# Row and column scores of the first attention issued alternately on disjoint strips, and y copied out of PSUM

**Profiler page.** One profiled execution on the slowest core, in us unless ns is written; L12 is line 12 of the kernel. 1 busy time (PEld: TensorE's weight loads), 2 busy tenths in 40 slices (PEclk: granted clock), 3 DMA queues, 4 the chain that ended last, 5 costly groups with the idle time before them and its releaser, 6 DMA issues.

```text
span 1502.9 us, 28566 instructions
## 1 busy us (share of the span) xinstructions
PE 1410.2 (94%) x9030; PEld 973.0 (65%) x9030; DVE 1029.8 (69%) x3977; ACT 1094.9 (73%) x2706; POOL 426.9 (28%) x525
## 2 busy tenths in 40 slices
PE   4989998999799999999999999999979999999994
PEld 3655555655466666666666666666668777877783
DVE  4655656565277777677777776767636888888886
ACT  2566756666488888888888888988757777877772
POOL 1111111110043333333333333333412332333323
PEclk9976858675699999999999999999989999999998
DMA  2000000001100000000000000000032111211200
GB/s 64 3 2 3 3 2 3 3 2 33 41 9 9 7 7 0 7 7 7 7 7 7 0 7 7 7 7 0 1 52 64 44 55 50 56 48 47 55 29 14
DMA packets 26625, 29.18 MB, mean 19 GB/s; under 512 B 2044, under 2 KB 16950, under 8 KB 26550
## 3 DMA queue, kind: packets, MB, share of 16 engines
q1 hardware_dynamic: 26550, 28.22, 6.8%
HBM read 25.46 MB, written 2.23 MB: 18 GB/s over the span
## 4 chain that ended last, share of the span: by engine, by line
PE 85%; DVE 6%; ACT 5%; issue 2%; POOL 1%; DMA 0%; POOLq 0%; SPq 0%; DVEq 0%; ACTq 0%
PE twin L831 10%; PE twin L842 9%; PE bank L706 8%; PE bank L736 7%; PE twin L726 7%; PE bank L587 6%; PE bank L696 5%; PE twin L749 4%; PE twin L687 4%; PE twin L717 4%; PE twin L688 4%; PE twin L550 4%; PE twin L715 4%; PE twin L536 3%; PE bank L516 2%
## 5 line engine op out<-in xcount | busy, mean ns | idle before, releaser
L389 POOL TENSOR_TENSOR shared<-shared,rblk 128x384 f32<-128x384 f32 x256 | 211.8, 827 | 439.9 <-DVE rblk L1282 439.9
L1149 DVE TENSOR_REDUCE nm<-twin 128x4 f32<-128x1024 f32 x128 | 156.7, 1224 | 130.9 <-PE twin L536 128.8
L1083 ACT ACTIVATE twin<-twin,vcols 128x512 f32<-128x512 f32 x256 | 171.5, 670 | 85.0 <-PE twin L831 82.6
L1371 DVE TENSOR_TENSOR hid_lo<-twin,hid_hi 128x512 fp32r<-128x512 f32 x256 | 166.3, 686 | 65.8 <-ACT hid_hi L1090 60.0
L1287 DVE COPY shared<-twin 128x384 f32<-128x384 f32 x256 | 142.2, 555 | 34.9 <-PE twin L726 34.9
L411 POOL TENSOR_TENSOR khat<-khat,rr 128x512 f32<-128x512 f32 x56 | 72.7, 1298 | 264.8 <-DVE rr L1388 264.8
L1090 ACT CAST hid_hi<-twin 128x512 fp32r<-128x512 f32 x256 | 147.8, 615 | 0.0
L936 ACT ACTIVATE hTres<-twin 128x1024 f32<-128x1024 f32 x128 | 130.6, 1023 | 16.8 <-PE twin L550 14.8
L706 PE MATMUL bank<-sq,blockones 128*128 128x512 f32 x256 | 135.0, 609 | 2.1 <-ACT sq L999 2.0
L726 PE MATMUL twin<-ident,shared 128*128 128x128 f32 x768 | 133.4, 283 | 3.2 <-POOL shared L389 1.8
L1018 ACT ACTIVATE shared<-shared,nmax 128x256 f32<-128x256 f32 x256 | 127.4, 498 | 0.0
(11 more groups left out here) (162 smaller groups left out, 3195.2 us busy)
## 6 DMA issues: line engine op xcount, KB each, us to landing
work<-gates_t SPq DMA_DIRECT2D x64, 256.0 KB, 3.3
fin<-in_L_ffn_w SPq DMA_DIRECT2D x16, 256.0 KB, 2.7
xres<-in_L_attn_x SPq DMA_DIRECT2D x4, 512.0 KB, 5.9
out<-fin SPq DMA_DIRECT2D x8, 256.0 KB, 2.2
stk<-nmT SPq DMA_DIRECT2D x64, 8.0 KB
wqkvo<-in_L_ffn_Wq SPq DMA_DIRECT2D x1, 512.0 KB, 3.9
wqkvo<-in_L_ffn_Wk SPq DMA_DIRECT2D x1, 512.0 KB, 4.7
wqkvo<-in_L_ffn_Wv SPq DMA_DIRECT2D x1, 512.0 KB, 5.3
```

Source lines behind the costliest of these rows:

```text
L389: nc.gpsimd.tensor_tensor(pr, pr, rblk[:, p % 2, t, :].unsqueeze(2).broadcast_to([P, 3, P]), ALU.mult).then_inc(b_pn, 1)
L1083: nc.scalar.activation(HB[c][:, :], HB[c][:, :], ACT.Gelu_apprx_tanh, bias=vcols[:, b1_at:b1_at + 1], scale=1.0).then_inc(c_gelu, 1)
L1149: nc.vector.tensor_reduce(dst, SR[:, :].rearrange("p (t i s) -> p t i s", t=2, i=ST), X_AXIS, ALU.max, negate=True).then_inc(a_max, 1)
L1371: nc.vector.tensor_tensor(hid_lo[:, s % 2, c, :], HB[c][:, :], hid_hi[:, s % 2, c, :].bitcast(F32), ALU.subtract).then_inc(c_lo, 1)
```

**Timings so far.**

| what | value |
|---|---|
| time, median of three | 1502.16 us (1501.22 to 1506.15) |
| profiled execution's own time, its span | 1504.67 us, 1502.9 us |
| busy share of the span: PE, PEld, DVE, ACT, POOL | 94%, 65%, 69%, 73%, 28% |
| chain that ended last: PE, DVE, ACT | 85%, 6%, 5% |
| mean granted clock | 0.926 |
| L1149, the maximum of the row scores, DVE | x128, mean 1224 ns, 156.7 us busy |
| L936, the exponential of the column scores, ACT | x128, mean 1023 ns, 130.6 us busy |

**Task.**

```python
def reference(x, w_qkv, w_out, ...):                 # x is (16, 256, 128) float32
    x = x + layernorm(attn1(layernorm(x)))           # first attention: 16 heads of 8, softmax over 256 keys
    x = x + layernorm(ffn(layernorm(x)))             # second attention (16 heads of 64, causal) and 8 experts
    return x

def attn1(x, w_qkv, w_out):
    q, k, v = einsum('bse,ef->bsf', x, w_qkv) ...    # B=16, S=256, E=128, H=16, D=8
    scores = einsum('bhsd,bhtd->bhst', q, k) / sqrt(8)
    out = einsum('bhst,bhtd->bhsd', softmax(scores), v)
    return einsum('bse,ef->bsf', out, w_out)
```

**Change tried.** It replaces the separate row and column scores by one function that issues two column products, two row products, two column products and two row products. The rows are those of the pair after the one that the columns are of, so the four products in a group of four lie on four different strips. The rows of the first pair are issued ahead of the loop. ACT copies the projected output y out of PSUM into `tmp`; DVE takes its statistics from there, and POOL instead of ACT normalizes it, one batch later. Most of the smaller work moves to other steps of the loop, and the waits follow it.

```diff
...
+            def a_norm_y(n):
+                pool.wait_ge(a_rstd[2], n + 1)
+                for i in range(ST):
+                    last = nc.gpsimd.tensor_scalar(tmp[:, ST + i, :], tmp[:, ST + i, :], mv3[:, 2, i, 0:1], rstd3[:, 2, i:i + 1],
+                                                   ALU.subtract, ALU.mult)
+                last.then_inc(a_yn, 1)
...
             for b in range(-1, NB):
+                if b >= 2:
+                    a_norm_y(b - 2)
+                    a_add_y(b - 2)
                 if b + 1 < NB:
                     a_max_parts(b + 1, 0)
                 if b + 3 < NB:
                     a_norm_x(b + 3)
-                if b >= 1:
-                    a_add_y(b - 1)
                 if b + 1 < NB:
                     a_max_parts(b + 1, 1)
+            for n in (NB - 2, NB - 1):
+                a_norm_y(n)
+                if n < NB - 1:
+                    a_add_y(n)
             a_add_y(NB - 1)
...
             def a_turn_x(n):
                 pe.wait_ge(a_xh, n + 1)
-                if n >= 1:
-                    pe.wait_ge(a_parts, n)
+                if n == 1:
+                    pe.wait_ge(a_parts, 1)
+                if n >= 2:
+                    pe.wait_ge(a_v, n - 1)
                 if n >= 4:
-                    pe.wait_ge(a_yn, n - 3)
...
-            def a_rows(n, k):
-                pe.wait_ge(a_exp, turn_of[n, "s", k // 4] + 1)
-                if n * NP + k >= 1:
-                    pe.wait_ge(a_max, n * NP + k)
-                for i in range(ST):
-                    for t in range(2):
-                        j = 2 * (k % 2) + t
-                        last = nc.tensor.matmul(SR[:, t * 512 + i * S:t * 512 + (i + 1) * S],
-                                                head(n % NBUF, 0, k // 2, j, SROWS, i * P, P),
-                                                head(n % NBUF, 1, k // 2, j, SROWS, 0, S), start=True, stop=True)
-                last.then_inc(a_s, 1)
-
-            def a_columns(n, k):
-                u = turn_of[n, "c", k]
-                if k % 4 == 0:
-                    pe.wait_ge(a_mr[k // 4], 32 * (n + 1))
-                if u >= 2:
-                    pe.wait_ge(a_exp, u - 1)
-                for i in range(ST):
-                    for t in range(2):
-                        j = 2 * (k % 2) + t
-                        last = nc.tensor.matmul(ST2[u % 2][:, t * 512 + i * S:t * 512 + (i + 1) * S],
-                                                head(n % NBUF, 1, k // 2, j, MROWS, i * P, P),
-                                                head(n % NBUF, 0, k // 2, j, MROWS, 0, S), start=True, stop=True)
-                last.then_inc(a_st, 1)
+            def row_product(r, i, t):
+                n, k = r // NP, r % NP
+                j = 2 * (k % 2) + t
+                return nc.tensor.matmul(SR[:, t * 512 + i * S:t * 512 + (i + 1) * S],
+                                        head(n % NBUF, 0, k // 2, j, SROWS, i * P, P),
+                                        head(n % NBUF, 1, k // 2, j, SROWS, 0, S), start=True, stop=True)
+
+            def column_product(n, k, i, t):
+                j = 2 * (k % 2) + t
+                return nc.tensor.matmul(ST2[turn_of[n, "c", k] % 2][:, t * 512 + i * S:t * 512 + (i + 1) * S],
+                                        head(n % NBUF, 1, k // 2, j, MROWS, i * P, P),
+                                        head(n % NBUF, 0, k // 2, j, MROWS, 0, S), start=True, stop=True)
+
+            def a_scores(b, k, r):
+                columns, rows = b >= 0, r < NB * NP
+                if columns:
+                    u = turn_of[b, "c", k]
+                    if k % 4 == 0:
+                        pe.wait_ge(a_mr[k // 4], 32 * (b + 1))
+                    if u >= 2:
+                        pe.wait_ge(a_exp, u - 1)
+                if rows:
+                    pe.wait_ge(a_exp, turn_of[r // NP, "s", r % NP // 4] + 1)
+                    if r >= 1:
+                        pe.wait_ge(a_max, r)
+                for i in range(ST):
+                    if columns:
+                        for t in range(2):
+                            last = column_product(b, k, i, t)
+                        if i == ST - 1:
+                            last.then_inc(a_st, 1)
+                    if rows:
+                        for t in range(2):
+                            last = row_product(r, i, t)
+                        if i == ST - 1:
+                            last.then_inc(a_s, 1)
...
             def a_turn_max(n, half):
                 pe.wait_ge(a_nmp, 2 * n + half + 1)
+                values_done = n * NG if half else (n - 1) * NG + 2
+                if values_done > 0:
+                    pe.wait_ge(a_og, values_done)
+                    pe.wait_ge(a_onat, values_done - 1)
...
-                pe.wait_ge(a_nmT, min(2 * NB, 2 * n + (2, 3, 3, 4)[g]))
+                pe.wait_ge(a_nmT, min(2 * n + 2 + g // 2, 2 * NB))
...
             for half in range(2):
                 a_strips(0, half)
+            a_project_qk(1)
+            a_scores(-1, NP - 1, 0)
             for b in range(-1, NB):
                 for k in range(NP):
-                    if b >= 0:
-                        a_columns(b, k)
-                    if b + 1 < NB:
-                        a_rows(b + 1, k)
+                    a_scores(b, k, (b + 1) * NP + k + 1)
+                    if k == 0 and b >= 1:
+                        a_values(b - 1, 3)
+                    if k >= 2 and k % 2 == 0 and b >= 0:
+                        a_values(b, (k - 2) // 2)
+                    if k == 1 and b >= 1:
+                        a_turn_outputs(b - 1, 3)
+                    if k >= 3 and k % 2 == 1 and b >= 0:
+                        a_turn_outputs(b, (k - 3) // 2)
+                    if k == 1 and b >= 0:
+                        a_turn_max(b, 1)
+                    if k == 5 and b + 1 < NB:
+                        a_turn_max(b + 1, 0)
                     if k in (3, 5) and b + 2 < NB:
                         a_strips(b + 2, (k - 3) // 2)
-                    if k == 0:
-                        if b >= 1:
-                            a_turn_outputs(b - 1, 2)
-                        if b >= 0:
-                            a_turn_max(b, 1)
-                        if b + 2 < NB:
-                            a_project_qk(b + 2)
-                    if k == 1 and b >= 1:
-                        a_values(b - 1, 3)
-                    if k == 2:
-                        if b >= 1:
-                            a_turn_outputs(b - 1, 3)
-                        if b + 1 < NB:
-                            a_project_v(b + 1)
+                    if k == 1 and b + 1 < NB:
+                        a_project_v(b + 1)
+                    if k == 2 and b >= 1:
+                        a_turn_onat(b - 1)
                     if k == 3 and b >= 1:
-                        a_turn_onat(b - 1)
-                    if k == 4:
-                        if b >= 0:
-                            a_turn_outputs(b, 0)
-                        if b + 1 < NB:
-                            a_turn_max(b + 1, 0)
-                        if b >= 1:
-                            a_project_out(b - 1)
-                    if k == 6 and b >= 0:
-                        a_turn_outputs(b, 1)
+                        a_project_out(b - 1)
+                    if k == 5 and b + 3 < NB:
+                        a_turn_x(b + 3)
                     if k == 7 and b + 3 < NB:
-                        a_turn_x(b + 3)
-                    if k >= 3 and k % 2 == 1 and b >= 0:
-                        a_values(b, (k - 3) // 2)
-            a_turn_outputs(NB - 1, 2)
+                        a_project_qk(b + 3)
...
-            def a_norm_y(n):
-                act.wait_ge(a_nb, n + 1)
+            def a_load_y(n):
+                act.wait_ge(a_y, n + 1)
                 if n >= 1:
                     act.wait_ge(a_ydone, n)
-                for i in range(ST):
-                    last = nc.scalar.activation(tmp[:, ST + i, :], Y1[:, i * P:(i + 1) * P], ACT.Identity,
-                                                bias=ynb[:, i:i + 1], scale=rstd3[:, 2, i:i + 1])
-                last.then_inc(a_yn, 1)
+                nc.scalar.copy(tmp[:, ST:2 * ST, :], Y1.rearrange("p (i d) -> p i d", i=ST)).then_inc(a_yc, 1)
 
...
             for b in range(-1, NB):
                 for k in range(NP):
-                    if k == 7 and b >= 1:
-                        a_norm_y(b - 1)
+                    if k == 3 and b >= 1:
+                        a_turned_out(b - 1)
+                    if k == 6 and b + 3 < NB:
+                        a_load_x(b + 3)
                     if b >= 0:
                         a_exp_of(b, k)
-                    if k == 0 and b + 2 < NB:
-                        a_high_parts(b + 2)
-                    if k == 1 and b >= 1:
-                        a_group_output((b - 1) * NG + 4)
-                    if k == 2 and b + 1 < NB:
```

(132 more changed lines are left out.)

**Outcome.** With the change the kernel takes 1416.41 us (median of four, 1407.92 to 1423.10) against 1503.62 us before. Ratios here leave out slow runs, those over 1.5% above the fastest of their kernel, so a ratio can differ a little from that of two medians.

A forecast was written before the change was run, and what follows sets the result against it. The prediction took the first stage to be bound by PE, most plainly at the half clock. About 55 half-clock steps giving 22 us and some 73 others giving 8 us made 30 us less: 1472 us, range 1440 to 1500 us.

The forecast's parts named there:

- The share of the half clock: First stage: about half its time at half clock, about 55 of 128 steps, giving 22 us; some 73 others 8 us.
- The move of y: First stage: normalizing y on POOL takes some 0.4 us a batch off ACT, which does not bind; two PE waits go.
- the products overlap on four strips: First-stage scores: eight products go from 1.41 to about 1.0 us at half clock, 0.4 us off each PE-bound step.
- the chain from the rows to their maximum to the next rows: First stage, full clock: products 0.6 us, then maximum 1.22; near 2.1 us a step against about 2.2, little won.
- The other side: First stage: longer rows chain, less busy PE at half clock more; 0.2 us more per step, 1528 us; slower: chance 0.14.

**Why the prediction was wrong.**

The direction was right and the size was not: 30 us were forecast, 87 us came (1416.4 us after 1503.6).

**The share of the half clock was taken as fixed.** The prediction read from the trace that about half of the first stage ran at the half clock, and then priced the change within each state: 0.4 us a step for 55 steps at the half clock, 0.1 us for 73 steps at the full one. That is the step that failed. The change took away the state itself: the granted clock of the stage, as recorded, went from 0.73 to 1.00, and by the durations of a matmul of known shape, which count the half-speed start too, from 0.70 to 0.97. This is the main cause of the outcome. The old order of work takes 3.31 us a step in the long stretches at half clock (9 steps from 99.6 to 129.4 us) and 2.15 us at the full one (measured with the copy of y alone put in); mixed, it took 2.71 us a step after the start. Bringing its 118 steps there to 2.15 would be worth 0.56 us each, 66 us. From 2.15 to the 1.96 us a step of the change at full clock is another 22 us. The last 4 of the 93 us between the two traces lie in the start of the stage.

**The move of y was judged to be off the path.** The prediction saw that ACT does not bind and that two waits of PE for y go, and gave them no time. One of them was the idle time of 1.38 us at step 7 of a batch. All nine times that it came, the clock fell from full to half, and only one of the ten falls before the stage's last steps came without it. With the copy of y out of PSUM alone, all else as before, the kernel took 1446.7 us, 60 us less than the kernel before beside it. With the values product merely issued ahead of that wait it took 1482.2 us, 24 us less. With holes of 2.3 us put back once a batch into the changed kernel, the clock fell again at eleven of 14 and it took 1462.3 us, 46 us more than the 1416.4 of the change.

**That the products overlap on four strips was right, and small.** The prediction had the eight products of a step go from 1.41 to 1.0 us at the half clock, 0.4 us less. They went from 1.22 to 0.79 us: the 1.41 was a sum of two durations that overlap by 0.19 us, and the new time was set too high by about as much, so that the 0.4 us was right by luck. At full clock they take 0.51 us, and there the chain from the rows to their maximum to the next rows stood close behind, as was foreseen: PE waited for that maximum 73 times, 32.9 us in all. But almost no step was left at the half clock for the 0.4 us to count in, and the alternation as such gave nothing: with columns and rows issued one group after the other the kernel took 1406.5 us. Of the 22 us at full clock, no run separates the even spread of the other work from the rows being one pair ahead: with the rows not ahead the kernel stayed in the half clock for the whole stage (1564.4 us).

**The other side named the clock, with the wrong sign.** The prediction feared that a less busy PE would get the half clock for more of the stage. After the change PE is less busy in the stage (26.2 of 30 us at full clock) than it was at the half clock (29.3), and keeps the full clock; with the rows not ahead it was busy 399 of 400 us and never got it.

What exactly lets the clock fall and rise stays open. Falls lie where PE idles or does little, and removing the idle time removes most of them. But a hole of 1.1 us, put back in each of 16 batches of the new order (1434.0 us), brought one fall, while the old order with the copy of y alone fell twice with a gap of only 0.47 us. The Trainium skill, page "TensorE: Matmul & The Clock Gate", section "Part 1: The HAM clock gate", has the clock throttled by default and released by PE's activity: the falls at the holes agree; the stage of 400 us at half speed with PE busy 99.8% of it does not, if busy time as a profile shows it is meant. Why that stage never came up was not tried further.

**What to carry to other kernels.**

Where the granted clock of a stretch is below full, look first at what PE does just before each fall. A short idle time can cost several times its own length: here 14 us of waiting stood for some 60 us. Price a change in both states of the clock, and ask whether it moves the kernel from one to the other before asking what it saves in either.

Before interleaving products by hand, look whether they overlap already once both are ready; a common wait in front of both can cost more than the interleaving brings.

**What the hardware showed that was not expected.**

- PE can be busy for 399 of 400 us and stay at half speed all that time (634 ns against 379 for the same matmul).
- The granted clock of a trace reads 1.00 until its first recorded change, whatever the speed is: after the change the matmuls of L615 take 634 ns up to 60.4 us and 379 ns from 64.4 us on, under a clock column of 1.00 throughout. The duration of a matmul of known shape is the surer sign. The Trainium skill says on the same page, in its section "Seeing it yourself", that such records have been observed to be unreliable; these runs agree.
- In the kernel before, nine of the ten returns of the clock from half to full that follow the ten falls came within 1 us of the end of the projection of q and k, which comes once a batch (L516, four matmuls of 128 rows and 256 columns, 1.91 us at the half clock; one from 240.11 to 242.02 us, the clock back at 242). When the first one after a fall brings no return, the next comes a whole batch later: from 99 to 133 us, and from 187.5 to 221.5 us. The other kernels do not bear this out as a rule: with the copy of y alone the clock came back 8.5 and 8.9 us after that projection, and with the rows not ahead the same projection, 1.91 us once a batch, brought no return in the whole stage.
- Matmuls on different strips overlap even where all of one group are issued ahead of the other: 0.79 us for eight, against 1.22 us for eight on the same two strips.
